# Two attention layers on one core: a third score bank, odd jobs moved into the pairs of banks, one feed-forward job per tile, private places for the first batch, gaps of 13 slots

**Profiler page.** How to read it: one execution, slowest core, us unless ns; L and a number is a source line. 1 busy time by engine, 2 the same in 40 slices (tenths; PEclk the granted TensorE clock), 3 DMA queues, 4 the chain that set the end, 5 groups by cost and what they waited for, 6 DMA issues and landing times. The chain is left out here.

```text
span 2459.8 us, 28683 instructions
## 1 busy us (share of the span) xinstructions
PE 2120.8 (86%) x9951; PEld 1395.6 (57%) x9951; DVE 1557.4 (63%) x2376; ACT 1134.5 (46%) x1275; POOL 855.7 (35%) x682
## 2 busy tenths in 40 slices
PE   0799899999998998999999695999999989139999
PEld 0544454454454554544545353788888768028887
DVE  2567357667657567576675447677746679975554
ACT  1255334445444445445454231222237756875554
POOL 1155425545626535445455323111103347000000
PEclk9999999899999999999999886999999989569999
DMA  6762276466564654665651415456458856954442
GB/s 166 192 167 60 87 174 148 135 151 159 139 159 123 160 149 115 171 155 141 151 144 46 132 43 175 168 212 241 163 181 310 301 174 216 342 178 161 153 152 91
DMA packets 239026, 398.79 MB, mean 162 GB/s; under 512 B 20458, under 2 KB 108666, under 8 KB 238108
## 3 DMA queue, kind: packets, MB, share of 16 engines
q1 hardware_dynamic: 238884, 396.97, 55.5%
HBM read 242.92 MB, written 153.21 MB: 161 GB/s over the span
## 5 line engine op out<-in xcount | busy, mean ns | idle before, releaser
L558 DVE TENSOR_REDUCE nmax<-psum 128x1 f32<-128x512 f32 x768 | 509.1, 685 | 298.8 <-PE psum L345 296.1
L707 POOL TENSOR_TENSOR acc<-p 128x1024 f32<-128x1024 f32 x192 | 457.5, 2394 | 427.5 <-PE psum L407 214.3
L487 ACT ACTIVATE p<-psum,key_bias 128x1024 f32<-128x1024 f32 x384 | 418.5, 1113 | 311.9 <-PE psum L361 295.1
L345 PE MATMUL psum<-kT,qs 102*128 102x512 f32 (+1 forms) x1024 | 426.6, 466 | 131.5 <-DVE nmax L558 77.4
L345 PEld LDWEIGHTS psum<-kT,qs 102*128 102x128 f32 (+1 forms) x1024 | 191.1, 198 | 354.1 <-DVE nmax L558 211.1
L361 PE MATMUL psum<-qs,kT 98*128 98x512 f32 (+1 forms) x1024 | 313.2, 408 | 2.3 <-DMA qs<-rows 1.8
L377 PE MATMUL psum<-p,v 128*32 128x512 f32 (+1 forms) x1536 | 286.5, 642 | 0.4 <-ACT p L487 0.4
L1286 PE MATMUL psum<-x_hl,gate_hl 128*128 128x512 f32 x1152 | 273.9, 396 | 4.6 <-issue 4.6
L1286 PE MATMUL psum<-x_hl,w_hl 128*128 128x512 f32 x1152 | 265.9, 393 | 2.5 <-ACT ev L1358 2.5
L1333 PE MATMUL psum<-w_hl,o_hl 128*128 128x512 f32 x1152 | 263.7, 392 | 4.8 <-issue 4.8
L1333 PEld LDWEIGHTS psum<-w_hl,o_hl 128*128 128x128 f32 x1152 | 217.9, 189 | 50.4 <-issue 4.9
(11 more groups left out here) (131 smaller groups left out, 2413.5 us busy)
## 6 DMA issues: line engine op xcount, KB each, us to landing
qs<-q_parts SPq DMA_DIRECT2D x192, 256.0 KB
raw_up<-up SPq DMA_DIRECT2D x90, 512.0 KB, 4.6
q_parts<-cq SPq DMA_DIRECT2D x128, 256.0 KB, 3.1
kT<-k_parts SPq DMA_DIRECT2D x96, 256.0 KB
gate<-ev SPq DMA_DIRECT2D x48, 512.0 KB, 3.6
work<-gate SPq DMA_DIRECT2D x48, 512.0 KB, 6.0
up<-ev SPq DMA_DIRECT2D x48, 512.0 KB, 3.1
x<-in_x SPq DMA_DIRECT2D x64, 256.0 KB, 4.2
```

The lines of the kernel that those rows point to most:

```text
L345: done = nc.tensor.matmul(d_bank(n), qs[0:K, g, k, P * j:P * j + P], kT[0:K, b % 2, 4 * g + k, :], start=(i == 0), stop=last)
L487: nc.scalar.activation(p[:, m % P_RING, 2 * pr:2 * pr + 2, :], pair(n), ACT.Exp, bias=key_bias[:, layer, b, kc:kc + 1]).then_inc(a_free, 1)
L558: nc.vector.tensor_reduce(nmax[:, group(ph, g) % 2, col:col + 1], d_bank(n), AX.X, ALU.max).then_inc(d_free, 1)
L707: nc.gpsimd.tensor_tensor(acc[:, k, hs, :], p[:, m % P_RING, hs, :], p[:, (m + 1) % P_RING, hs, :], ALU.add).then_inc(acc_step, 1)
```

**Old kernel.**

| what | value |
|---|---|
| median of 3 runs | 2450.21 us |
| profiled execution, own time | 2461.56 us |
| its span | 2459.8 us |
| mean granted TensorE clock | 0.942 of full speed |
| TensorE busy | 2120.8 us (86%) |
| weight loads busy | 1395.6 us (57%) |
| VectorE busy | 1557.4 us (63%) |
| ScalarE busy | 1134.5 us (46%) |
| GpSimd busy | 855.7 us (35%) |
| TensorE busy in 0 to 100 us | 28.54 us |
| TensorE busy in 300 to 1300 us | 922.8 us |

**Task.**

```python
x = x + jnp.tanh(g_xattn[0]) * _L0_xattn_ref(ctx_2048, _layernorm(x), L0_xattn_b, itok_Bx1_68_817)   # 16 heads, softmax
x = x + jnp.tanh(g_ffn[0]) * _L0_ffn_ref(_layernorm(x), weight, aux1, aux2, bias)                     # tanh(h@w@a1@a2 + bias)
x = x + jnp.tanh(g_xattn[1]) * _L1_xattn_ref(ctx_2048, _layernorm(x), mask_BxS2_ik0, L1_xattn_b)      # 8 heads, softmax
x = x + jnp.tanh(g_ffn[1]) * _L1_ffn_ref(_layernorm(x), w_gate, w_up, w_down)                         # quantised, I = 1536
```

**Patch.**

- Scores go to three banks in turn (0, 1, 7); the bank that odd jobs had to themselves (7) is the third, and all odd jobs now take their turn in the pairs of banks.
- A query tile is copied out of its bank twice by ScalarE, into the high and the low place, and VectorE subtracts in SBUF; before, VectorE read the bank.
- A feed-forward tile is one job with 512 columns instead of two with 256.
- The key and query tiles of the first batch have places of their own (in `p`, not yet in use), with a semaphore for each group; the key tiles are loaded at the start from ScalarE's queue. The first loads of x come ahead of the constants; the preparation of the constants moves into slot -8.
- The weight matrices to fold are loaded from slot 0 on, into places of their own (memory that the second batch's keys use later), and folded in slots 4 to 15; before, they were loaded before the first keys' rows and folded from slot 0 on.
- The gaps are 13 slots, not 18; the end of the second phase's jobs moves four slots back.

The core of the diff:

```diff
-GAPS = 18, 18
+GAPS = 13, 13
+FIRST_SLOT, PREP_SLOT, FOLD_SLOT, FOLD_END = -30, -8, 4, 15
...
+        self.put(self.sp, FOLD_SLOT - 4, "weights")
         self.chains(1)
-        for stage, i, half in ((st, i, half) for st in (0, 1) for i in range(C) for half in (0, 1)):
-            self.claim_x(4 * stage, ("fold", stage, i, half))
+        at = FOLD_SLOT - 1
+        for stage in (0, 1):
+            at = max([self.claim_x(at + 1, ("fold", stage, i, half)) for i in range(C) for half in (0, 1)])
+        assert at <= FOLD_END
...
-        self.claim_x(at, ("qT", ph, t), (1,))
+        self.claim_x(at, ("qT", ph, t), (1, 0))
...
-                self.put(self.sp, at, "k_load", b, g)
-                self.put(self.act, at + 1, "k_high", b, g)
-                self.put(self.pool, at + 2, "k_low", b, g)
-                self.put(self.sp, at + 3, "k_store", b, g)
+                if b:
+                    self.put(self.sp, at, "k_load", b, g)
+                self.put(self.act, at + 1 if b else s - 16, "k_high", b, g)
+                self.put(self.pool, at + 2 if b else s - (14, 11, 10, 9)[g], "k_low", b, g)
+                self.put(self.sp, at + 3 if b else s - (14, 4, 3, -1)[g], "k_store", b, g)
...
-                self.put(self.sp, at + (2 if b else 1) * t - 3, "x_load", "q0", b, t)
+                self.put(self.sp, at + 2 * t - 3 if b else FIRST_SLOT, "x_load", "q0", b, t)
...
+            if not layer:
+                self.put(self.sp, s + 4 * g - 5, "k_bias", b, g)
+        end = s + 4 * (G - 1) + LAG_B + 7 + 4 * (ph == 1)
...
-            for half in (0, 1):
-                at = self.claim_x(at + (1 if half == 0 else 0), ("f", ph, t, half), (1, 0))
-            f_end = at + (self.x.get((at, 0)) == ("f", ph, t, 1))
+            at = self.claim_x(at + 1, ("f", ph, t), (1, 0))
+            f_end = at + (self.x.get((at, 0)) == ("f", ph, t))
...
+    with ExitStack() as stage:
+        spare = stage.enter_context(nc.sbuf_tensor("spare", [P, 2, G, C, D], F32))
...
-    w1t, w2 = p[:, 0, :, :], p[:, 1, :, :]
-    w0t, mid = v[:, 1, :, :], o_sb[:, :, :]
+    w1t, w2, w0t, mid = (spare[:, 1, g, :, :] for g in range(G))
...
-    d_bank = lambda n: psum[:, n % 2, :]
+    d_bank = lambda n: psum[:, (0, 1, 7)[n % 3], :]
     pair = lambda n: psum[:, 2 + 2 * (n % 2):4 + 2 * (n % 2), :]
-    o_bank, the_x_bank = psum[:, 6, :], psum[:, 7, :]
-
+    o_bank = psum[:, 6, :]
...
+    def k_both(b, g):
+
+        return (p[:, 0, 0:2, :], p[:, 0, 2:4, :], p[:, 1, 0:2, :])[g - 1] if b == 0 and g else ck[:, :, :]
+
+    def q_both(ph, t):
+        return (p[:, 1, 2:4, :], p[:, 2, 0:2, :], p[:, 2, 2:4, :])[t - 1] if ph == 0 and t else cq[:, :, :]
+
+    def q_stored(eng, ph, t):
+
+        eng.wait_ge(q_out[t], 32 * sum(w[2] == t and n <= plan.Q["qT", ph, t] for w, n in plan.Q.items()))
+
+    def q_place_free(eng, ph, t):
+
+        n = plan.Q["qT", ph, t]
+        if n >= T:
+            was = next(w for w, m in plan.Q.items() if m == (n - 1 if n > T else 0))
+            q_stored(eng, *was[1:])
...
-            if n >= 2:
-                pe.wait_ge(d_free, n - 1)
+            if n >= 3:
+                pe.wait_ge(d_free, n - 2)
...
-            full = a_full if what in plan.IN_PAIR else x_full
-            if what in plan.IN_PAIR:
-                n = plan.A[what]
-                x_bank = pair(n)[:, 0, :]
-                if n >= 2:
-                    pe.wait_ge(a_free, n - 1)
-            else:
-                n = plan.X[what]
-                x_bank = the_x_bank
-                pe.wait_ge(x_act, n)
-                lows = sum(plan.X[w] < n for w in plan.Q)
-                if lows:
-                    pe.wait_ge(q_low, lows)
+            n = plan.A[what]
+            x_bank = pair(n)[:, 0, :]
+            if n >= 2:
+                pe.wait_ge(a_free, n - 1)
...
-                t, k = what[2:]
-                taken(pe, ("fT", ph, t))
-                if what == ("f", 0, 0, 0):
+                taken(pe, ("fT", ph, what[2]))
+                if what == ("f", 0, 0):
                     pe.wait_ge(f_row_in, 16)
-                nc.tensor.matmul(x_bank[:, 0:256], ones2[32:34, :], rows[32:34, 256 * k:256 * k + 256], start=True, stop=False)
+                nc.tensor.matmul(x_bank, ones2[32:34, :], rows[32:34, :], start=True, stop=False)
                 for c in range(C):
-                    done = nc.tensor.matmul(x_bank[:, 0:256], xnT[:, c, :], w_ffn[:, c, 256 * k:256 * k + 256],
-                                            start=False, stop=(c == C - 1))
+                    done = nc.tensor.matmul(x_bank, xnT[:, c, :], w_ffn[:, c, :], start=False, stop=(c == C - 1))
...
-        pe.wait_ge(consts_in, N_CONSTS)
+        pe.wait_ge(ident_in, 16)
         pe.wait_ge(prep_pool, 3)
         for s in plan.slots:
+            if s == PREP_SLOT:
+                pe.wait_ge(consts_in, N_CONSTS)
...
-                act.wait_ge(q_out, 32 * plan.Q[what])
-                done = nc.scalar.activation(cq[:, 0, :].bitcast(F32R), x_bank, ACT.Copy)
+                q_place_free(act, ph, what[2])
+                both = q_both(ph, what[2])
+                nc.scalar.activation(both[:, 0, :].bitcast(F32R), x_bank, ACT.Copy)
+                done = nc.scalar.activation(both[:, 1, :], x_bank, ACT.Copy)
...
+        for g in range(G):
+            act.dma_start(k_both(0, g)[:, 1, :], dram["kt"][0, g]).then_inc(k_raw[g], 16)
...
-            n = plan.X["qT", ph, t]
-            dve.wait_ge(x_act, n + 1)
-            dve.wait_ge(q_out, 32 * plan.Q["qT", ph, t])
-            nc.vector.tensor_tensor(cq[:, 1, :].bitcast(F32R), the_x_bank, cq[:, 0, :], ALU.subtract).then_inc(q_low, 1)
+            taken(dve, ("qT", ph, t))
+            both = q_both(ph, t)
...
-            elif b == 0 and g == 0:
-                sp.wait_ge(bias_out, 32)
+            elif b == 1:
+                for k in (0, 1):
+                    taken(sp, ("fold", int(g > 1), C - 1, k))
             to = kT[:, b % 2, 4 * g:4 * g + 4, :].bitcast(F32)
             for k, part in enumerate((0, 0, 1)):
                 sp.dma_start(to[32 * k:32 * k + 32], spread(dram["k_parts"][b, part, g])).then_inc(k_in[b % 2][g], 16)
-            sp.dma_start(to[ROWS_QK:ROWS_BIAS], dram["k_bias"][b].unsqueeze(1).broadcast_to([6, 4, S])).then_inc(k_in[b % 2][g], 16)
+
+        def k_bias(b, g):
+            if b == 0 and g == 0:
+                sp.wait_ge(prep, 9)
+                sp.wait_ge(prep_pool, 4)
+                sp.dma_start(dram["k_bias"][:, 0:2, :], b_ones).then_inc(bias_out, 16)
+                sp.dma_start(dram["k_bias"][:, 2:6, :], b_out).then_inc(bias_out, 16)
+                sp.dma_start(rows[33:34, :].bitcast(F32), f_low[1:2]).then_inc(f_row_in, 16)
+                sp.wait_ge(bias_out, 32)
+            to = kT[ROWS_QK:ROWS_BIAS, b % 2, 4 * g:4 * g + 4, :].bitcast(F32)
...
-                    for out, name in ((w1t, "w1t"), (w2, "L0_ffn_aux_weight2"), (w0t, "w0t")):
-                        sp.dma_start(out, dram[name].rearrange("(c p) d -> p c d", p=P)).then_inc(weights_in, 16)
...
+            if s == FIRST_SLOT:
+                constants()
```

More of the change, by code:

```diff
@@ L130, in query @@
         at = self.claim_dve(at + 1, "norm", kind, ph, t) + 1
-        while any((k, 1) in self.x and self.x[k, 1][0] == "qT" for k in (at - 1, at + 1)) or (at, 1) in self.x:
+        while any(self.x.get((s, k), "-")[0] == "qT" for s in (at - 1, at, at + 1) for k in (0, 1)) or (
+                (at, 0) in self.x and (at, 1) in self.x):
             at += 1
-        self.claim_x(at, ("qT", ph, t), (1,))
+        self.claim_x(at, ("qT", ph, t), (1, 0))
         self.put(self.sp, at + 1, "q_store", ph, t)
@@ L183, in number @@
         self.slots = range(first, last + 1)
-        self.IN_PAIR = {what for (_, k), what in self.x.items() if k == 0}
-        d, a, v, x = [], [], [], []
+        d, a, v = [], [], []
         for s in self.slots:
             for what in self.pe_steps(s):
-                (d if what[0] in ("S", "sumT", "back") else a if what[0] == "ST" or what in self.IN_PAIR else
-                 v if what[0] == "PV" else x).append(what)
-        self.D, self.A, self.V, self.X = ({w: n for n, w in enumerate(k)} for k in (d, a, v, x))
+                (d if what[0] in ("S", "sumT", "back") else v if what[0] == "PV" else a).append(what)
+        self.D, self.A, self.V = ({w: n for n, w in enumerate(k)} for k in (d, a, v))
         def count(jobs, *kinds):
@@ L201, in number @@
         self.Y_MAX = count(self.dve, "y_max")
-        self.Q = {w: n for n, w in enumerate(w for w in self.X if w[0] == "qT")}
+        self.Q = {w: n for n, w in enumerate(w for w in self.A if w[0] == "qT")}
         self.LOAD = count(self.sp, "x_load")
-        self.K = count(self.sp, "k_load")
         tiles = {}
@@ L279, in phase1 @@
     o_full, o_free = sem("o_full"), sem("o_free")
-    x_full, x_act, q_low = sem("x_full"), sem("x_act"), sem("q_low")
+    q_low = sem("q_low")
```

(148 more changed lines are left out.)

26 lines of the change are left out of this document (4 added, 22 removed).

**After the run.** The edit hardly moved the run time (+0.38%).

The changed kernel takes 2461.51 us (median of 20 runs, 2449.84 to 2469.18) against 2450.45 us before (median of 20): a ratio of 1.0038, 95% interval 1.0027 to 1.005. It is 11 us slower; 93 us faster was forecast.

What follows compares the result with a forecast made beforehand. It took TensorE as the bound in phase 1 (busy 92% from 300 to 1300 us) and the query-tile chain and its loads at the start; 2450 - 37 - 20 - 40 - 6 + 10 = 2357 us, range 2312 to 2402 us.

Steps and rivals of the forecast that it cites:

- the start: Before the first scores: own places for query tiles, x loaded first; first scores near 35 us, four slots in 12; -37 us.
- the feed-forward: Feed-forward matmuls: 256 passes of 512 columns at 0.45 us instead of 512 of 256, and half the bias; taken as -20 us.
- the banks: Score banks in PSUM: -40 us from a third bank, +10 us for odd jobs in the pairs and ScalarE's second copy.
- the gaps: Both gaps: five slots fewer bring the query loads forward and shorten waits such as the last gap's 18.3 us; -6 us.
- the later folding: Weight folding that now comes later, after the start: about 10 of the 47 us won there go back.
- The third bank: Scores in phase 1: a further bank takes 40 of the 63.1 us they wait for VectorE's maxima; -40 us.
- the odd jobs in the pairs: Odd jobs wait for the exponents of the pairs of banks, and ScalarE copies each query tile twice; +10 us.
- 0.5 us in each slot from odd jobs in the pairs: Slower case: odd jobs hold up turned scores in 256 slots, 128 us; start wins only 25, bank 15; 2538 us; slower 0.04.

**Why the prediction was wrong.**

The main cause of the result is where the jobs fall. With the feed-forward tile as one job, it claims one slot less; everything behind it moves up, and the subtraction of a query tile and a feed-forward sum meet in one slot of VectorE (16 slots instead of 3). In one of these slots, at 890 to 895 us of the trace, VectorE waits 1.85 us for ScalarE's copies, works 2.8 us on the two jobs and the statistics, and comes late to the row maxima; TensorE idles for 2.89 us, and its granted clock is 0.50 in the 8 us behind it. With the same single job put back into the slots of the halves, the kernel took 2425.92 us, 0.988 of the time before; with the jobs moved up it took 2467.58 us, 1.0062 of it (gaps of 18 slots in both). That is 1.8%, some 44 us, more than the whole loss of the change. The length of the job isn't it, since it is the same in both.

That the slots cost the time is shown by these two runs. That it is this meeting of two jobs is shown in part. With VectorE's subtraction one slot later, the crowded plan took 0.9938 of the time before instead of 1.0062; but this took away VectorE's wait for ScalarE's copies at every query tile (77.2 us to 0.5 in 300 to 1300 us), and the faster layout still has 73.0 us of it.

Against the forecast, the start fell short by 22 us, the feed-forward by 49 and the banks by 31; the 6 us of the gaps fit what was measured, though that is within the noise. Term by term, in ratios to the kernel before:

- **The start, -37 us: right mechanism, too large.** With the new start alone the kernel took 0.9938 of the time, -15 us. The first scores came at 37.77 us, near the 35 forecast, but four slots then took 34 us instead of 12, so that 23 of the 47 us came that far; that 8 of them were lost again later is near the 10 set aside for the later folding. The step that failed is that places for the first batch would end the waits for stores: the second batch's query tiles still share one, and one such store, which SyncE issued 10 us after the tile was ready, held ScalarE for 20.81 us and through VectorE's order TensorE for 12.97 us.
- **The feed-forward, -20 us: the step that failed.** It priced TensorE's passes and put what the shorter list of jobs does to the slots of all later jobs at nothing. (Its own sum is off too: 0.255 us a half and 0.45 us a full pass give 16 us, half of the bias 12, together 28 and not 25.) Put back to halves, the kernel with all the rest and gaps of 18 took 0.9943, as one job 1.0062: in the change, the single job costs 1.2%, 29 us. The price itself was well bracketed (0.41 to 0.54 us a pass): 0.486 us where the one job stands in the slots that two halves would have. That kernel is 0.6%, 15 us, faster than the one with halves (measured at different times; intervals 0.9844 to 0.9916 and 0.9922 to 0.9964). In the changed kernel it is 0.533 us, since many jobs run at the lower clock.
- **The third bank, -40 us, and the odd jobs in the pairs, +10 us: the sum of 30 us didn't come.** With halves, the third bank and all odd jobs in the pairs, the kernel took 0.9943, with two score banks and a bank for odd jobs 0.9938: no difference. The step that failed is that a further bank would take 40 of the 63 us of TensorE's waits for the maxima. With three banks and halves there were 44 waits and not 67 in 300 to 1300 us, but the longest was 4.1 us and not 2.8, and the sum 57.9 us and not 56.5. (The 0.41 us that the forecast gives a score matmul isn't the mean of the trace before, which is 0.45 us for the scores of the first layer, 349.3 us for 768.) Once the odd jobs are in the pairs and the plan is crowded, the bank is worth much: with the third bank alone taken out, the changed kernel took 2536.86 us, 75 us more. What the odd jobs in the pairs cost by themselves, and how the 75 us come about, wasn't measured.
- **The gaps, -6 us: not contradicted, not shown.** The changed kernel is at 1.0038, with gaps of 18 at 1.0062, and the intervals overlap. The wait at the last gap fell from 18.3 to 10.7 us, and one of 10.9 us appeared at the first. With gaps of 18 and all else as changed there was one of 20.9 us, so the waits for queries were not shortened (21.6 us against 20.9); one of 11.8 us at the first gap, for a normalised tile, was gone.

The steps add up, from one of these kernels to the next: -0.62% (start), +0.05% (banks), +1.19% (single job), -0.24% (gaps) make +0.38%, which is what was measured. They add up by construction, for each is the difference of two runs in one chain. The prediction gave a slower kernel a chance of 0.04, and the way to it that it named, 0.5 us in each slot from odd jobs in the pairs, wasn't the one that came.

In 300 to 1300 us the loss has two parts, idle time (103 against 77 us of a thousand) and the granted clock (0.94 against 0.97). As an estimate, 0.03 of the clock over some 900 busy us is 27 us, as much as the 26 us of idle time, so neither is plainly the larger. The Trainium skill, "TensorE: Matmul & The Clock Gate", section "A second HAM failure mode: psum-queue depth-cycling", tells of a bf16 kernel in which short idle times between groups of matmuls, while PSUM banks are cycled, let the clock swing between its two levels. The trace agrees for this f32 kernel: the same eight matmuls took 3.70 us at one place and 6.52 us behind an idle stretch of 2.89 us.

**What to carry to other kernels.**

In a static plan, a job that becomes shorter or claims one slot less moves every job behind it: list for each engine what now shares a slot, above all two jobs ahead of the heaviest slot, before pricing the matmuls. An engine that goes through its jobs in order passes each wait on: put work that waits for another engine behind the work that the bottleneck is waiting for, and then look at what the engine that issues its transfer sends behind it. A bank or place freed by moving jobs elsewhere isn't a gain by itself; count what the jobs cost where they go.

**What the runs showed of the hardware.**

Most idle stretches of TensorE of only 1.9 to 2.9 us were followed by half clock, in a kernel that is busy 90% of the time. Of the waits for maxima of that length in 300 to 1300 us, 14 of 15 in the changed kernel and 9 of 11 in the kernel before had a granted clock below 1.00 in the 8 us behind them; behind one of 1.93 us (to 1086.80 us) it stayed at 1.00. The mean granted clock in that stretch is 0.97 before, 0.94 after, 0.98 with the start alone, and 0.93 with two score banks.

A pass of 128x512 in f32 is 3.70 / 8 = 0.46 us at full clock. The eight that took 6.52 us, 0.82 us each, ran at 0.50 up to 904 us, at 0.65 in the next microsecond and at 1.00 for the rest, so a pass wholly at half clock takes more than that.

The clock alone doesn't rank the kernels. The one with halves and all odd jobs in the pairs and the one with a single job in the crowded plan (gaps of 18 in both) have 0.95 in that stretch, and differ by 15 us of idle time in a thousand (TensorE busy 915.34 against 900.65 us). With the start alone the kernel took the same time as with halves in the pairs (2438.95 and 2439.41 us), at a mean granted clock of 0.948 and 0.936 over the whole execution.
